# Key groups of eight tiles, the last one of two, in place of fourteen groups of seven, in a two-layer Perceiver kernel

## The chip, the cores and the metric

The kernel runs on one core of a Trainium2 chip. The metric is the device time of one execution in microseconds (us), the median of several runs. Five engines work side by side and meet only at semaphores: TensorE (PE, matrix products), VectorE (DVE), ScalarE (ACT), GpSimd (POOL) and SyncE (SP), which issues the transfers.

## The reference, cut to what matters

Two layers run over 128 latent queries of width 256. Each begins with cross attention of 16 heads of 16 dimensions over the same 12544 context rows:

```python
k = ctx @ Wk + bk;  v = ctx @ Wv + bv          # 12544 x 256, per layer
s = (layernorm(x) @ Wq + bq) . k / 4           # 16 heads, 128 x 12544
s = s + (mask - 1) * 10000                     # layer 0 alone
x = softmax(s) . v                             # then Wo in layer 1
```

Behind it stand a small linear attention and feed-forward parts in layer 0, a recurrent mixing and a convolution in layer 1. They work on 128 rows and are not touched by the change, except that key and value sections of the next layer are placed between their steps.

## The kernel before, in words

The 12544 keys are 98 tiles of 128. A group ("block" in the names) is TILES = 7 tiles, 896 keys, and a layer has NB = 14 groups. The softmax is computed with a running maximum per group: all scores of a group are first computed in short precision (bf16) to find a bound of each head's maximum, then once more in fp32, tile by tile, with that bound taken off ahead of the exponent.

For each head and each half of a group there is one *maxima product*, q_high times k_high, of HALF = 448 columns (`product`), so 32 a group, and VectorE reduces each to one column (`maximum`: in layer 0 with the mask added, L946, in layer 1 without, L949). `chain` makes the running maximum of them, three small operations (L965, L968, L975). Keys and values of a group are projected in *sections*: four key sections of 448 columns (`keys_in`, L1332) and four value sections of 2, 2, 1 and 2 tiles (`values_in`, L1317).

All engines follow one order, written out tile by tile. On TensorE a tile is: `scores` (bias products L1395, then L1399), maxima products "behind the scores", `weigh` (L1418: the probabilities of the tile before times its values, added up in ps_out over a group), maxima products "behind the weighing", a key or value section, and maxima products "ahead". These belong to the next group or the one after. The three counts stand in `count_at`, with SCORED_AT and WEIGHED_AT. On VectorE the order is: the ahead pair of the tile before, the first scored maximum, in layer 0 the addition of the mask to half of the scores (`bias_first`, L1007), the other maxima. ScalarE takes the other half of the scores out of PSUM (L669), GpSimd adds the mask to it (`add_bias`, L514), ScalarE makes the exponents (L676; L681 in layer 1) and takes the sections out of PSUM (L636, L643).

PSUM has eight banks: four for scores (ps_scores), two for maxima (ps_max), one for sections and for one maxima product of a tile (ps_proj), one for the weighed sums (ps_out). `max_bank` and MAX_BANK say which product goes where. `proj_free` lets TensorE wait until the last reader of ps_proj is through. `lent` hands the first scores bank to other work once the tile's scores are read.

Between groups the maxima are turned by TensorE (`turn_max`, L1435) and become rows of the bias product, and the sums of the group behind are copied, turned (`turn_sums`, L1429) and added to acc (`add_sums`, L998). The last group of a layer has no maxima left to make and borrows ps_max for every second tile (`is_last`). In layer 1 the first two groups are split in two stages each, so that work can begin early.

## Time and profile before

| | |
|---|---|
| median of 3 runs | 1016.34 us (1014.98 to 1018.03) |
| the profiled execution | 1017.67 us, span 1015.9 us |
| TensorE busy | 975.3 us (96% of the span) |
| VectorE, ScalarE, GpSimd busy | 735.7, 677.9, 434.4 us |
| granted clock of TensorE, mean of the core | 0.994 |

The span is the time from the first to the last recorded instruction; the metric has a little more around it. A busy time is a sum over the whole span, and the stages differ: GpSimd works in layer 0 and hardly at all later. The middle of the span, some 50 us between the layers, is a chain of short steps.

### The profile page before, as it was taken

The numbers are of one execution on the slowest core, as the hardware profiler recorded it, in microseconds if no ns is written. First come the engines' busy times: TensorE is split into PE (matmuls) and PEld (weight loads), VectorE is DVE, ScalarE is ACT, GpSimd is POOL, SyncE is SP. The second block draws the span as 40 slices with busy tenths as digits, with TensorE's granted clock in tenths as the row PEclk, the third lists the DMA queues.
The fourth block names the chain that finished last, engine by engine and source line by source line (L and its number), as shares of the span: only waits on it lengthen the run. The fifth ranks groups of instructions, "written<-read, shape, count | busy, mean of one in ns | idle before, by whom it ended". The sixth has DMA issues, their size and how long they took to land.

```text
span 1015.9 us, 37764 instructions
## 1 busy us (share of the span) xinstructions
PE 975.3 (96%) x16380; PEld 599.1 (59%) x16381; DVE 735.7 (72%) x1719; ACT 677.9 (67%) x963; POOL 434.4 (43%) x396
## 2 busy tenths in 40 slices
PE   8899999999999999999887899999999999999987
PEld 3356555655565655656563566666666666666666
DVE  5788888888888888887547776655665655666466
ACT  2777887787787878787563556656566665656653
POOL 4369898899888889884100100111111010100000
PEclk9999999999999999999999999999999999999999
DMA  8411122012201222014014001111001111000000
GB/s 325 135 35 54 64 75 73 23 56 75 75 22 56 74 76 67 10 57 165 1 39 159 2 4 37 39 38 39 23 19 38 39 39 39 2 3 3 2 2 5
DMA packets 15829, 53.11 MB, mean 52 GB/s; under 512 B 4400, under 2 KB 6064, under 8 KB 14768
## 3 DMA queue, kind: packets, MB, share of 16 engines
q1 hardware_dynamic: 15664, 50.70, 14.5%
q8 instruction: 129, 2.11, 0.9%
q14 instruction: 36, 0.29, 0.1%
HBM read 50.56 MB, written 0.13 MB: 50 GB/s over the span
## 4 chain that ended last, share of the span: by engine, by line
PE 76%; issue 7%; ACT 6%; DVE 6%; POOL 4%; DMA 1%; SPq 0%; POOLq 0%; DVEq 0%; ACTq 0%
PE ps_out L1418 14%; PE ps_scores L1399 14%; PE ps_proj L1317 13%; PE ps_proj L1332 11%; PE ps_max L1339 7%; POOL probs L514 4%; PE ps_scores L1395 4%; PE ps_scores L1317 3%; ACT probs L681 2%; ACT probs L676 2%; PE ps_scores L1429 1%; ACT probs L669 1%; DVE tile_max L949 1%; DMA bq<-in_L_xattn_bq 1%; PE ps_scores L1332 1%
## 5 line engine op out<-in xcount | busy, mean ns | idle before, releaser
L949 DVE TENSOR_REDUCE tile_max<-ps_max 128x1 f32<-128x448 f32 x339 | 198.7, 619 | 138.3 <-PE ps_max L1339 130.7
L946 DVE CUSTOM_DVE_ANT_0 unread<-ps_max,masks 128x448 bf16<-128x448 f32 x367 | 215.2, 621 | 57.7 <-PE ps_max L1339 56.1
L514 POOL TENSOR_TENSOR probs<-probs,masks 128x512 f32<-128x512 f32 x182 | 229.9, 1285 | 58.5 <-ACT probs L669 57.3
L681 ACT ACTIVATE probs<-ps_scores 128x1024 f32<-128x1024 f32 x193 | 187.3, 1021 | 78.8 <-PE ps_scores L1399 78.7
L676 ACT ACTIVATE probs<-probs 128x1024 f32<-128x1024 f32 x196 | 207.6, 1059 | 37.2 <-DVE probs L1007 28.4
L1399 PE MATMUL ps_scores<-q_pad,k_full 32*128 32x256 f32 x3088 | 230.4, 375 | 0.0
L1418 PE MATMUL ps_out<-probs,values 128*32 128x128 f32 x6272 | 222.1, 278 | 3.5 <-ACT probs L676 3.1
L1418 PEld LDWEIGHTS ps_out<-probs,values 128*32 128x32 f32 x6272 | 157.0, 110 | 63.1 <-issue 44.4
L1399 PEld LDWEIGHTS ps_scores<-q_pad,k_full 32*128 32x128 f32 x3088 | 191.5, 185 | 0.5
L1339 PE MATMUL ps_max<-k_high,q_high 32*128 32x448 bf16 x710 | 162.1, 358 | 7.9 <-DVE tile_max L949 4.4
L1332 PE MATMUL ps_proj<-ctx_t,wk 128*32 128x448 f32 x1552 | 166.2, 546 | 0.2 <-DVE tile_max L946 0.2
L505 POOL CAST k_high<-k_full 128x896 bf16<-128x896 f32 x55 | 51.2, 934 | 237.2 <-ACT k_full L636 205.6
L1317 PE MATMUL ps_proj<-wv,ctx_t 128*32 128x256 f32 x2400 | 144.4, 381 | 0.1
L1339 PEld LDWEIGHTS ps_max<-k_high,q_high 32*128 32x128 bf16 x710 | 42.4, 91 | 144.6 <-issue 68.4
L1007 DVE TENSOR_TENSOR probs<-ps_scores,masks 128x1024 f32<-128x1024 f32 x91 | 111.1, 1221 | 1.3 <-PE ps_scores L1399 1.3
L643 ACT COPY values<-ps_proj 128x512 f32<-128x512 f32 x75 | 43.9, 586 | 98.0 <-PE ps_proj L1317 98.0
L1395 PE MATMUL ps_scores<-max_rows,minus 32*128 32x512 bf16 x772 | 104.2, 380 | 4.8 <-ACT max_rows L655 1.7
L1317 PEld LDWEIGHTS ps_proj<-wv,ctx_t 128*32 128x32 f32 x2400 | 72.9, 110 | 53.0 <-issue 6.4
L669 ACT COPY probs<-ps_scores 128x512 f32<-128x512 f32 x182 | 96.8, 586 | 0.3
L520 POOL TENSOR_TENSOR max_step<-max_wide 128x16 f32<-128x16 bf16 x30 | 7.4, 247 | 204.6 <-DVE max_wide L975 204.6
L636 ACT ACTIVATE k_full<-ps_proj,bk 128x448 f32<-128x448 f32 x97 | 61.0, 629 | 36.8 <-PE ps_proj L1332 35.4
L1332 PEld LDWEIGHTS ps_proj<-ctx_t,wk 128*32 128x32 f32 x1552 | 42.6, 110 | 56.0 <-issue 51.1
(304 smaller groups left out, 927.4 us busy)
## 6 DMA issues: line engine op xcount, KB each, us to landing
ctx_t<-in_ctx_t SPq DMA_DIRECT2D x27, 896.0 KB, 5.4
masks<-in_mask_n SPq DMA_DIRECT2D x14, 448.0 KB, 3.5
masks<-in_mask_t SPq DMA_DIRECT2D x14, 448.0 KB, 3.6
room_w<-in_L_attn_f_w SPq DMA_DIRECT2D x2, 1024.0 KB, 8.7
room_w<-in_L_ffn_w SPq DMA_DIRECT2D x2, 1024.0 KB, 7.1
room_w<-in_L_ffn_w_gate SPq DMA_DIRECT2D x1, 1024.0 KB, 10.6
room_w<-in_L_ffn_w_up SPq DMA_DIRECT2D x1, 1024.0 KB, 12.8
room_w<-in_L_ffn_w_down SPq DMA_DIRECT2D x1, 1024.0 KB, 14.8
```

What stands on the lines that cost most here:

```text
L514: nc.gpsimd.tensor_tensor(p, p, three(mask_t[m % 2], TILES)[:, t, :].unsqueeze(1).to_broadcast([P, 4, P]), ALU.add).then_inc(sig("bias_add ...
L676: nc.scalar.activation(prob(T, half), prob(T, half), ACT.Exp).then_inc(sig(f"exp_done{half}"), 1)
L681: nc.scalar.activation(prob(T, half), scores_half(T, half), ACT.Exp).then_inc(sig(f"exp_done{half}"), 1)
L946: ins = v.tensor_tensor_reduce(unread[:, j % 2, :], max_bank(m, j)[:, 0:HALF], mask_n[m % 2][:, HALF * half:HALF * (half + 1)], 1.0, -3e38 ...
L949: ins = v.tensor_reduce(tile_max[:, h, half:half + 1], max_bank(m, j)[:, 0:HALF], AX_X, ALU.max)
L1007: v.tensor_tensor(prob(T, 0).rearrange("p (h q) -> p h q", h=8), ps_scores[:, 0:2, :].rearrange("p a (h q) -> p (a h) q", q=P), three(mask ...
L1317: last = mm(bank[32 * g:32 * (g + 1), D * (t - at.start):D * (t - at.start + 1)], ctx_t[m % 3][:, c, keys], wv[l][:, c, :], start=(c == 0) ...
L1332: last = mm(bank[32 * g:32 * (g + 1), 0:HALF], wk[l][:, c, dims], ctx_t[m % 3][:, c, HALF * half:HALF * (half + 1)], start=(c == 0), stop= ...
L1339: mm(bank[:, 0:HALF], q_high[rows, c, zz, :], k_high[m % 2][rows, c, HALF * half:HALF * (half + 1)], start=True, stop=True).then_inc(sig(" ...
L1395: mm(banks[g], minus16[rows, :], max_rows[stage(m, t) % 2][rows, :], start=True, stop=True)
L1399: last = mm(banks[g][:, D * c:D * (c + 1)], k_full[m % 3][rows, c, P * t:P * (t + 1)], q_pad[rows, c, :], start=False, stop=True, skip_gro ...
L1418: last = mm(ps_out[VW * g:VW * (g + 1), P * c:P * (c + 1)], values[m % 2][:, t, h, :], prob(T, half)[:, P * o:P * (o + 1)], start=(in_stag ...
```

## The change

A group is now GT = 8 tiles, 1024 keys, and a layer has NG = 13 groups: twelve of eight tiles and a last one of two (98 = 12 x 8 + 2). Each maxima product and each key section has 512 columns, a whole PSUM bank. Per tile there are four maxima products: two behind the scores, two ahead, and none behind the weighing, except at the start of each layer. Each tile has one section, key sections at even tiles, value sections of two tiles at odd ones. The last group has 16 products and two key sections of 256 columns and one value section. The context is laid out tile by tile in memory.

The turns move too. The sums are turned into ps_out, where they came from, right behind the scored maxima of the second tile; the section of that tile then stands ahead of the weighing. The maxima are turned in both layers in the last tile, behind the weighing, into the lent scores bank; in layer 0 they were turned into ps_proj ahead of the weighing. The running maximum is made in the seventh tile, ahead of the last. The tiles with borrowed banks (`lone`) are now the last six of the twelfth group and the two of the thirteenth. The ternary weights of the last feed-forward part use the room of a context buffer, and the GpSimd makes four pieces of weights in a group in place of three.

```diff
-TILES = 7
+TILES = 1
 KB = TILES * P
 NB = SK // KB
-HALF = KB // 2
+GT = 8
+GK = GT * P
+NG = -(-NB // GT)
+HALF = GK // 2
...
-        SCORED_AT = ((2, 1, 2, 1, 2, 1, 1), (2, 2, 2, 2, 2, 2, 2))
-        WEIGHED_AT = ((0, 2, 0, 2, 0, 2, 2), (0, 2, 0, 2, 0, 0, 0))
...
+        SUMS_AT, WEIGHTS_AT = 1, 2
+        CHAIN_AT, ROWS_AT = 6, 7
...
             elif m == 0:
-                now = (1, 2, 2) if t == WEIGHTS_AT else (2, 2, 2) if t < LAST_AT else (1, 2, 0) if t == LAST_AT else now
-            elif n + 1 < NB and t <= LAST_AT:
-                now = (first, middle, 2 if t < LAST_AT else 0)
-            if n + 2 < NB and m != NB:
-                ahead = (0, 0, 2) if t == LAST_AT else (first, middle, 2) if t > LAST_AT else ahead
+                now = (2, 2, 2) if t < 3 else (2, 0, 2) if t < CHAIN_AT else (2, 0, 0) if t == CHAIN_AT else now
+            elif n + 1 < NG and size(m + 1) < GT:
+                now = ((2, 0, 2), (2, 0, 2), (2, 0, 0))[t] if t < 3 else now
+            elif n + 1 < NG and t <= CHAIN_AT:
+                now = (2, 0, 2 if t < CHAIN_AT else 0)
+            if n + 2 < NG and m != NG:
+                ahead = (0, 0, 2) if t == CHAIN_AT else (2, 0, 2) if t > CHAIN_AT else ahead
...
         KEYS_AT = {0: 0, 2: 1, 4: 2, 6: 3}
-        VALUES_AT = {1: 0, 3: 1, 5: 3}
-        LENT_VALUES_AT = {5: 2}
+        VALUES_AT = {1: 0, 3: 1, 5: 2, 7: 3}
...
             def projections(m, t):
-                if t in LENT_VALUES_AT and values_in_block(m + 1):
-                    values_in(m + 1, LENT_VALUES_AT[t], lent(m, t))
-                if rowed(m, t) and m >= NB:
+                if rowed(m, t):
                     turn_max(rowed(m, t), lent(m, t))
...
-                        if rowed(m, t) and m < NB:
-                            proj_free(("max_copied", rowed(m, t) + 1))
-                            turn_max(rowed(m, t))
-                        if sums_turned_in(m, t) and is_last(m):
-                            proj_free(("acc_added", stage(m, t)))
-                            turn_sums(stage(m, t) - 1)
+                        if sums_turned_in(m, t):
+                            turn_sums(stage(m, t) - 1, ps_out)
+                            projections(m, t)
+                            pe.wait_ge(sig("acc_added"), stage(m, t))
```

The first place is on TensorE, the second tile of a group in layer 0. Before, one product stands behind the scores (L1339), and behind the weighing (L1418) come two more, the turn of the sums and the value section:

```order
L1395 MATMUL ps_scores<-max_rows,minus 128x512 x4
L1399 MATMUL ps_scores<-q_pad,k_full 128x256 x8
L1339 MATMUL ps_proj<-k_high,q_high 128x448
L1418 MATMUL ps_out<-probs,values 32x128 x16
L1339 MATMUL ps_max<-k_high,q_high 128x448 x2
L1429 MATMUL ps_scores<-ident,out_t 128x128 x4
L1317 MATMUL ps_proj<-wv,ctx_t 32x256 x16
L1339 MATMUL ps_max<-k_high,q_high 128x448 x2
```

The same tile after (L1425 and L1429 are the scores, L1375 the maxima, L1459 the turn, L1353 the values, L1448 the weighing):

```order
L1425 MATMUL ps_scores<-max_rows,minus 128x512 x4
L1429 MATMUL ps_scores<-q_pad,k_full 128x256 x8
L1375 MATMUL ps_proj<-k_high,q_high 128x512
L1375 MATMUL ps_max<-k_high,q_high 128x512
L1459 MATMUL ps_out<-ident,out_t 128x128 x4
L1353 MATMUL ps_proj<-wv,ctx_t 32x256 x16
L1448 MATMUL ps_out<-probs,values 32x128 x16
L1375 MATMUL ps_max<-k_high,q_high 128x512 x2
```

The middle pair is gone, the turn goes to ps_out, and the weighing has moved behind the section. The second place is again on TensorE, the last tile of a group in layer 0, before:

```order
L1395 MATMUL ps_scores<-max_rows,minus 128x512 x4
L1399 MATMUL ps_scores<-q_pad,k_full 128x256 x8
L1339 MATMUL ps_max<-k_high,q_high 128x448
L1435 MATMUL ps_proj<-ident,max_wide 128x128 x4
L1418 MATMUL ps_out<-probs,values 32x128 x16
L1339 MATMUL ps_max<-k_high,q_high 128x448 x2
L1332 MATMUL ps_proj<-ctx_t,wk 32x448 x8
```

And after, where L1465 is the turn of the maxima:

```order
L1425 MATMUL ps_scores<-max_rows,minus 128x512 x4
L1429 MATMUL ps_scores<-q_pad,k_full 128x256 x8
L1375 MATMUL ps_max<-k_high,q_high 128x512
L1375 MATMUL ps_proj<-k_high,q_high 128x512
L1448 MATMUL ps_out<-probs,values 32x128 x16
L1465 MATMUL ps_scores<-ident,max_wide 128x128 x4
L1353 MATMUL ps_proj<-wv,ctx_t 32x256 x16
```

The turn moved behind the weighing and into ps_scores, a bank that this tile's own scores were in. The third place is on VectorE, around the running maximum of a layer 0 group, after (an ISA row is a maximum, with a read of its result behind it; L1047 adds the mask):

```order
L985 ISA unread,tile_max<-ps_proj,masks 128x512
...
L1047 TENSOR_TENSOR probs<-ps_scores,masks 128x1024
L985 ISA unread,tile_max<-ps_max,masks 128x512
...
L1005 TENSOR_REDUCE block_max<-tile_max 128x16
L1008 TENSOR_SCALAR block_max<-block_max 128x16
L1015 TENSOR_TENSOR max_wide<-block_max,max_wide 128x2x4x2
L985 ISA unread,tile_max<-ps_max,masks 128x512
```

Before, the three operations had the same neighbours, but stood in the sixth of seven tiles, the one with two value sections on TensorE; now they stand in the seventh of eight, a tile with one key section.

## Rows read from the trace of the kernel before

**Rows 1.** The page: the span and the busy times.

```profile
span 1015.9 us, 37764 instructions
...
PE 975.3 (96%) x16380; PEld 599.1 (59%) x16381; DVE 735.7 (72%) x1719; ACT 677.9 (67%) x963; POOL 434.4 (43%) x396
```

**Rows 2.** Timeline of PE (start, length, in us), group starts of both layers.

```profile
171.96 0.57 PE L1395 MATMUL ps_scores<-max_rows,minus 32*128 32x512 bf16 x4
...
204.61 0.57 PE L1395 MATMUL ps_scores<-max_rows,minus 32*128 32x512 bf16 x4
...
738.15 0.56 PE L1395 MATMUL ps_scores<-max_rows,minus 32*128 32x512 bf16 x4
...
769.44 0.56 PE L1395 MATMUL ps_scores<-max_rows,minus 32*128 32x512 bf16 x4
```

**Rows 3.** Groups of instructions by form, DVE: busy us, mean ns, idle before.

```profile
L949 DVE TENSOR_REDUCE tile_max<-ps_max 128x1 f32<-128x448 f32 x339 | 198.7, 619 | 138.3 <-PE ps_max L1339 130.7 <-PE ps_proj L1339 4.6
...
L958 DVE TENSOR_REDUCE tile_max<-ps_scores 128x2 f32<-128x896 f32 x6 | 6.2, 1084 | 1.6 <-PE ps_scores L1339 1.6
```

**Rows 4.** Timeline of PE, the third tile of a group in layer 0.

```profile
181.54 0.36 PE L1339 MATMUL ps_max<-k_high,q_high 32*128 32x448 bf16 x2
...
182.63 0.35 PE L1339 MATMUL ps_proj<-k_high,q_high 32*128 32x448 bf16 x1
...
183.81 1.69 PE L1332 MATMUL ps_proj<-ctx_t,wk 128*32 128x448 f32 x16
185.43 0.36 PE L1339 MATMUL ps_max<-k_high,q_high 32*128 32x448 bf16 x2
```

**Rows 5.** Timeline of DVE, the same tile.

```profile
181.93 0.62 DVE L946 CUSTOM_DVE_ANT_0 unread<-ps_max,masks 128x448 bf16<-128x448 f32 x1 [1.22 <-PE ps_max L1339]
...
183.06 0.62 DVE L946 CUSTOM_DVE_ANT_0 unread<-ps_proj,masks 128x448 bf16<-128x448 f32 x1
...
183.61 1.22 DVE L1007 TENSOR_TENSOR probs<-ps_scores,masks 128x1024 f32<-128x1024 f32 x1
...
184.75 0.61 DVE L946 CUSTOM_DVE_ANT_0 unread<-ps_max,masks 128x448 bf16<-128x448 f32 x1
```

**Rows 6.** Timeline of PE, layer 1, a tile with a middle pair and one without.

```profile
752.46 1.08 PE L1418 MATMUL ps_out<-probs,values 128*32 128x128 f32 x32
753.47 0.36 PE L1339 MATMUL ps_max<-k_high,q_high 32*128 32x448 bf16 x2
753.82 1.93 PE L1317 MATMUL ps_proj<-wv,ctx_t 128*32 128x256 f32 x32
755.68 0.36 PE L1339 MATMUL ps_max<-k_high,q_high 32*128 32x448 bf16 x2
...
757.07 1.08 PE L1418 MATMUL ps_out<-probs,values 128*32 128x128 f32 x32
757.97 0.57 PE L1332 MATMUL ps_proj<-ctx_t,wk 128*32 128x448 f32 x4
```

**Rows 7.** Timeline, layer 1: DVE reads ps_proj, PE's weight load waits for it.

```profile
659.28 0.61 DVE L949 TENSOR_REDUCE tile_max<-ps_proj 128x1 f32<-128x448 f32 x1
...
659.95 0.35 PEld L1317 LDWEIGHTS ps_proj<-wv,ctx_t 128*32 128x32 f32 x9 [0.25 <-DVE tile_max L949]
```

**Rows 8.** Timeline of DVE, the running maximum of a layer 0 group.

```profile
198.52 0.19 DVE L965 TENSOR_REDUCE block_max<-tile_max 128x16 f32<-128x32 f32 x1
...
200.35 0.62 DVE L946 CUSTOM_DVE_ANT_0 unread<-ps_max,masks 128x448 bf16<-128x448 f32 x1
```

**Rows 9.** Timeline of PE, layer 1, the last tile of a group.

```profile
766.36 1.08 PE L1418 MATMUL ps_out<-probs,values 128*32 128x128 f32 x32
767.46 0.40 PE L1435 MATMUL ps_scores<-ident,max_wide 128*128 128x128 bf16 x4
```

**Rows 10.** The page, costliest groups: GpSimd's mask additions.

```profile
L514 POOL TENSOR_TENSOR probs<-probs,masks 128x512 f32<-128x512 f32 x182 | 229.9, 1285 | 58.5 <-ACT probs L669 57.3
```

**Rows 11.** Timeline of PE, two tiles of the last group of layer 0.

```profile
480.72 0.39 PE L1395 MATMUL ps_max<-max_rows,minus 32*128 32x512 bf16 x2
...
483.54 0.40 PE L1395 MATMUL ps_scores<-max_rows,minus 32*128 32x512 bf16 x4
```

490 lines of the change are left out of this document (256 added, 234 removed).

## The prediction

> **What bounds the kernel now.** I read the page first: the profiled execution lasts 1015.9 us in its span, and TensorE is busy for 96% of it [rows 1]. Then I cut the two attention layers into groups by the first bias product of each (L1395). They repeat to 0.05 us: seven tiles take 32.65 us in layer 0 (171.96 to 204.61) and 31.29 us in layer 1 (738.15 to 769.44) [rows 2]. That is 4.66 and 4.47 us a tile, and 196 tiles are some 890 us of the span. So the question is how long a group of eight takes. The total of columns that TensorE streams is the same before and after; what can change is drains between kinds of work, and who waits for whom inside a tile.
>
> A plain tile of layer 0 is read in two timelines. On TensorE [rows 4]: the pair of maxima products made ahead starts at 181.54 (call it 0), the two scored products at +1.09, the key section at +2.27, the next tile at +3.89. On VectorE [rows 5]: the ahead pair is read from +0.39, the scored product in ps_proj from +1.52, the mask addition from +2.07, the last maximum from +3.21. The reader is to see how close they run: VectorE lets go of ps_proj 0.67 us after it begins to read it (659.28 to 659.95, where TensorE did wait for it) [rows 7], which here is +2.19, and TensorE comes for the bank at +2.27. TensorE is ahead by a margin of 0.08 us.
>
> **The change, part by part.**
>
> *Wider maxima.* VectorE takes 619 ns for 448 columns and 1084 ns for 896 [rows 3], so 1.04 ns a column, and 64 more columns cost 0.07 us. It starts one every 0.55 us now [rows 5], hence every 0.62 us after. A product of TensorE streams 64 columns more at 2.4 GHz, 0.03 us.
>
> *The plain tile after.* VectorE begins the ahead pair at 0.39 + 0.03 = 0.42, is through it at 0.42 + 2 x 0.62 = 1.66, and lets go of ps_proj at 1.66 + 0.67 + 0.07 = 2.40. TensorE would arrive at 2.27 + 0.03 = 2.30. The margin of 0.08 turns into a wait of 0.10, in every tile, in both layers (layer 1's reductions have the same cadence within 10 ns). Behind the wait stand the section and all of the next tile. A key section lasts 1.62 us (183.81 to 185.43) [rows 4]; its 64 columns more are 14% of it, 0.21, so 1.83. A value section of two tiles lasts 1.86 us (753.82 to 755.68) [rows 6]. Tiles are then 4.23 (keys) and 4.26 us (values). In layer 0 the other loop closes at nearly the same point: mask addition at 1.66 + 0.62 = 2.28, last maximum 1.14 us later (183.61 to 184.75) at 3.42, bank free by about 3.42 + 0.74 = 4.16. It just fits. The bounds: a wait of 0 (if the read starts 0.1 earlier than I work out) to 0.15.
>
> *What is no longer there.* Middle pairs, between weighing and projection: a weighing followed by a section takes 0.90 us (757.07 to 757.97), one with a pair between 1.36 us (752.46 to 753.82) [rows 6], so each costs 0.46. Layer 1 has two in seven tiles, layer 0 four, and the one-tile value section into ps_scores is gone. This is a real saving of TensorE, some 0.13 us a tile in layer 1 and 0.26 in layer 0. Here a rule of the Trainium skill points the same way.
>
> The page "VectorE: DVE Perf Modes", section "The TRN2 errata — SBUF-src ops pay a fixed extra latency per instruction", advises tiles of at least 512 elements so that the fixed part is paid less often. The rows agree on a fixed part: 0.55 us of cadence less 448 x 1.04 ns is 0.08 us, and 96 instructions fewer (896 to 800) would be 7.7 us of VectorE. By the rows above this total is not what decides, by the rule it would be; it has its own chance below.
>
> *Turning the sums (second tile of a group).* They now go through ps_out, right behind the scored maxima, and the value section stands ahead of the weighing. The section still wants ps_proj at 2.40, so it ends at 4.26, and the weighing before an ahead pair takes 1.01 us (752.46 to 753.47) [rows 6]: 5.27 us. The wait for the addition into acc is covered by the section. Uncovered it is about half a microsecond; that happens at the two places with no section in that tile, the end of each layer.
>
> *Turning the maxima (last tile).* In layer 0 this went to ps_proj before the weighing and waited for nothing of its tile. Now it goes into lent ps_scores, behind the weighing, and waits for that tile's mask addition. Worse, the running maximum (L965, L968, L975) is made in the tile before, behind that tile's last maximum, and VectorE has it in front of the next ahead pair: from 198.52 to the next read at 200.35 it is 1.83 us [rows 8]. It used to lie in the longest tile, with two value sections; now it lies in a plain one. It starts at about 3.42 + 0.72 = 4.14 and ends between 4.9 (if GpSimd is idle behind its addition, which is likely for a part, since it waits for this very result) and 5.97. I take 5.6, which is 1.35 into the last tile. Two ahead maxima, one scored, then the mask addition (1.22 us): 1.35 + 3 x 0.62 + 1.22 = 4.43, to TensorE 4.5. Turn 0.40 [rows 9], section 1.86: the last tile of a layer 0 group is 6.7 us, between 5.9 and 7.0. TensorE alone would need 1.40 + 0.90 + 0.40 + 1.86 = 4.6. In layer 1 there is no mask: weighing 1.10 us with its wait for the exponents (766.36 to 767.46) [rows 9], so 1.40 + 1.10 + 0.40 + 1.86 = 4.76.
>
> *The groups.* Layer 0: 4 x 4.24 + 2 x 4.27 + 5.27 + 6.7 = 37.5 us, against 32.65 x 8/7 = 37.3: +0.2. Layer 1: 4 x 4.23 + 2 x 4.26 + 5.27 + 4.76 = 35.5, against 35.8: -0.3.
>
> *The sum, in us.* First maxima of layer 0, VectorE bound: 32 x 0.07 = 2.1, and larger sections, +2.6. First group of layer 0: both scored maxima there are read ahead of the mask, the second in ps_proj, so the section comes 0.62 later in five tiles, +3.1 (0 if earlier waits already cover it). Ten steady groups of layer 0: +2.0 (-6 to +7). Close of layer 0: before, the last seven tiles have no sections and take 2.82 us (480.72 to 483.54) [rows 11]; now the lone tiles begin at the third tile of the group before last, and the key sections of layer 1's first group (1.83) stand among them. I estimate that a third of their time is hidden, and with the uncovered sum +3.3. The middle chain between the layers: covered, 0, at most +2 if wider sections end later than the chain's waits. Layer 1: first two groups, with 80 maxima of the wider kind, +2.7; nine steady groups, -2.6; the tenth has two short key sections where four full ones stood, -2.4; the end with its uncovered sum, +1.2. Together 2.6 + 3.1 + 2.0 + 3.3 - 1.1 = +9.9. The profiled execution had 1017.67 us, so 1027.6; it stands 1.3 above the median of the runs, 1016.34, so for a median **1026 us**.
>
> **The rivals.** (a) *Faster: the turn of the maxima finds its bank free and TensorE runs at its own work.* Then the last tile of a layer 0 group is 4.6, not 6.7: 11 x 2.1 = 23 us less, about 1003. It decides from a wait below roughly 1.2 us, where the sum turns to zero. For it: TensorE's saving is real. Against it: three maxima and a mask addition alone, with no delay by the running maximum, end at 3.5, so the wait is at least 1.2. Chance 0.13. (b) *VectorE's total decides, by the count of its instructions* (the rule above): 1016.3 - 7.7 = 1009. Against it: VectorE already sits idle for products of TensorE, 138.3 us in total ahead of one group of its reductions alone [rows 3]. Chance 0.07. (c) *No change*: the running maximum takes 0.8 us in place of 1.5 (-0.7 x 11 = -8) and the rest stands, 1018. Chance 0.15. (d) *Slower still: GpSimd falls behind.* Its additions take 2 x 1.285 us a tile [rows 10]; with masks, casts and now four pieces of weights a group in place of three it has about 34.5 us of work in 37.5. If its queue slips, the second half of each weighing waits: 0.2 us a tile over 80 tiles is 16, so 1042. Chance 0.1. (e) That the change moves only what it says and the transfers matter: both orders load the same bytes in as long pieces, one group ahead, no chance worth a number. My forecast with its terms as given, 1019.5 to 1034: 0.55.
>
> **How the numbers follow.** A measurement here tells 0.3%, 3 us, so below 1013.3 is faster and above 1019.4 slower. Faster has (a), (b): 0.20. Same: (c) for the most part, 0.14. Slower: the forecast, (d) and the rest, 0.66. The range 1008 to 1037 leaves out most of (a) and the upper half of (d). The likeliest case's own range is 1019.5 to 1034.
>
> **What would show it.** Plain tiles of 4.23 to 4.27 us between first bias products, with VectorE named as the releaser of key and value sections; if they are 4.14, the wait does not exist. Last tiles of layer 0 groups of 6 to 7 us with TensorE idle 1.5 to 2 us ahead of L1465, and in layer 1 of 4.8. A layer 0 group of 37.5 and a layer 1 group of 35.5. L1018-type tiles at the end of layer 0 longer than 2.82 where a key section stands. What would make me wrong above all is the length of the running maximum beside an idle GpSimd, and the estimate for the close of layer 0.

## The result, and the profile after

The changed kernel takes 1027.78 us (median of 4 runs, 1026.18 to 1030.78), the kernel before 1016.52 in the same comparison: a ratio of 1.0114, with a 95% interval of 1.0086 to 1.0143. It is 11 us slower; the forecast was 1026. The profiled execution is the longest of the four, 1030.78 us, and two of the terms below have to be read with that in mind.

The page of the changed kernel: span, busy times, and the chain that ended last.

```profile
span 1029.0 us, 36813 instructions
PE 956.2 (93%) x16058; PEld 585.9 (57%) x16059; DVE 711.0 (69%) x1569; ACT 669.5 (65%) x929; POOL 429.3 (42%) x383
...
PE 72%; DVE 15%; issue 9%; ACT 3%; DMA 1%; POOL 0%; DVEq 0%; SPq 0%; POOLq 0%; ACTq 0%
```

TensorE is busy for 19 us less than before [rows 1], and the span is 13 us longer: what it saves it spends on waiting, and more. VectorE's reductions have their new length (groups of instructions by form, DVE; busy us, mean ns, idle before), against 619 ns [rows 3]:

```profile
L985 DVE CUSTOM_DVE_ANT_0 unread<-ps_max,masks 128x512 bf16<-128x512 f32 x281 | 184.9, 686 | 71.8 <-PE ps_max L1375 70.0 <-PE ps_proj L1375 0.7
L988 DVE TENSOR_REDUCE tile_max<-ps_max 128x1 f32<-128x512 f32 x281 | 183.1, 684 | 145.8 <-PE ps_max L1375 142.4 <-PE ps_proj L1375 2.9
```

A group of eight tiles, by first bias products on PE as in [rows 2]:

```profile
198.33 0.39 PE L1425 MATMUL ps_scores<-max_rows,minus 32*128 32x512 bf16 x2
...
235.98 0.39 PE L1425 MATMUL ps_scores<-max_rows,minus 32*128 32x512 bf16 x2
...
746.78 0.39 PE L1425 MATMUL ps_scores<-max_rows,minus 32*128 32x512 bf16 x2
...
782.02 0.39 PE L1425 MATMUL ps_scores<-max_rows,minus 32*128 32x512 bf16 x2
```

That is 37.65 us in layer 0 (forecast 37.5; eight tiles before were 37.3) and 35.24 in layer 1 (forecast 35.5; before 35.8).

Cut at the same first bias products, the stretches of the two profiled executions stand so (tile numbers run from 0 to 195 through both layers, the last column is the prediction's term):

| stretch | before | after | difference | forecast |
|---|---|---|---|---|
| up to tile 0 | 35.85 | 40.25 | +4.4 | +2.6 |
| tiles 0 to 7, the first group | 41.04 | 44.81 | +3.8 | +3.1 |
| tiles 8 to 87, ten groups | 374.75 | 374.17 | -0.6 | +2.0 |
| tiles 88 to 96, close of layer 0 | 31.90 | 39.14 | +7.2 | +3.3 |
| tile 97 and the middle | 61.77 | 66.24 | +4.5 | 0 |
| tiles 98 to 113, layer 1's first two groups | 76.73 | 76.48 | -0.3 | +2.7 |
| tiles 114 to 185, nine groups | 320.51 | 314.46 | -6.0 | -2.6, and -2.4 for the tenth |
| the rest | 73.37 | 73.45 | +0.1 | +1.2 |
| sum | | | +13.1 | +9.9 |

Some of these stretches hold a drop of TensorE's granted clock to about half, 3.4 us long, in one execution and not in another. After, there is one in tile 7, one in tile 96 and one in tile 99; before, one in tile 0 and two in tiles 99 and 100. Each of the three after costs 1.2 to 1.6 us (tile 7 8.16 for 6.54 us, tile 96 4.02 for 2.83, tile 99 5.85 for 4.29, against kernels below that run the same tile at full clock). Layer 0's ten groups, the middle and layer 1's nine groups have none in either.

**The plain tile.** The third tile of the same group, on PE and on DVE, to be held against [rows 4, 5].

```profile
207.71 0.39 PE L1375 MATMUL ps_max<-k_high,q_high 32*128 32x512 bf16 x2
...
208.81 0.37 PE L1375 MATMUL ps_proj<-k_high,q_high 32*128 32x512 bf16 x1
208.89 0.39 PE L1375 MATMUL ps_max<-k_high,q_high 32*128 32x512 bf16 x1
209.20 1.08 PE L1448 MATMUL ps_out<-probs,values 128*32 128x128 f32 x32
210.11 1.92 PE L1368 MATMUL ps_proj<-ctx_t,wk 128*32 128x512 f32 x16
211.97 0.39 PE L1375 MATMUL ps_max<-k_high,q_high 32*128 32x512 bf16 x2
```

```profile
208.13 0.69 DVE L985 CUSTOM_DVE_ANT_0 unread<-ps_max,masks 128x512 bf16<-128x512 f32 x1 [1.13 <-PE ps_max L1375]
208.75 0.69 DVE L985 CUSTOM_DVE_ANT_0 unread<-ps_max,masks 128x512 bf16<-128x512 f32 x1
209.36 0.69 DVE L985 CUSTOM_DVE_ANT_0 unread<-ps_proj,masks 128x512 bf16<-128x512 f32 x1
209.97 1.22 DVE L1047 TENSOR_TENSOR probs<-ps_scores,masks 128x1024 f32<-128x1024 f32 x1
```

The tile lasts 4.26 us, as forecast. Look at where the second scored product stands. It goes into ps_max, 0.08 behind the first, at +1.18. Its bank is the one that VectorE's first reading frees, and that reading ends when the second begins, at 208.75 or +1.04. The section comes 0.91 behind the weighing, where with no wait it was 0.90 [rows 6]: there is next to nothing for it to wait for. The experiments settle what this means.

**The last tile of a layer 0 group** (DVE, GpSimd, PE; the running maximum before is in [rows 8]).

```profile
228.87 0.19 DVE L1005 TENSOR_REDUCE block_max<-tile_max 128x16 f32<-128x32 f32 x1
229.09 1.17 DVE L1008 TENSOR_SCALAR block_max<-block_max 128x16 f32<-128x16 f32 x1
230.30 0.23 DVE L1015 TENSOR_TENSOR max_wide<-block_max,max_wide 128x16 bf16<-128x16 f32 x1
230.66 0.69 DVE L985 CUSTOM_DVE_ANT_0 unread<-ps_max,masks 128x512 bf16<-128x512 f32 x1
...
232.50 1.22 DVE L1047 TENSOR_TENSOR probs<-ps_scores,masks 128x1024 f32<-128x1024 f32 x1
```

```profile
227.71 2.53 POOL L559 TENSOR_TENSOR probs<-probs,masks 128x512 f32<-128x512 f32 x2
```

```profile
231.42 0.39 PE L1375 MATMUL ps_max<-k_high,q_high 32*128 32x512 bf16 x1 [0.74 <-DVE tile_max L985]
231.73 1.08 PE L1448 MATMUL ps_out<-probs,values 128*32 128x128 f32 x32
233.78 0.40 PE L1465 MATMUL ps_scores<-ident,max_wide 128*128 128x128 bf16 x4 [0.96 <-DVE probs L1047]
234.10 1.93 PE L1353 MATMUL ps_proj<-wv,ctx_t 128*32 128x256 f32 x32
```

The tile begins at 229.21 and lasts 6.77 us (6.48 in the group before it; forecast 6.7). Two waits make it so, 0.74 us for a bank and 0.96 for the mask addition, 1.70 together. VectorE begins the first reading 1.45 us into the tile, held up by L1008, which ends when GpSimd's addition ends, at 230.24. L1008 goes through 1.17, 1.00 and 0.78 us in every three groups, and the last tile with it, through 6.77, 6.68 and 6.47; in the kernel before, the same operation took 0.85 to 0.89.

The section on the chip says that the engines meet only at semaphores. Here VectorE's instruction is stretched by GpSimd's with no semaphore between them.

### The profile page after: what moved, and what is told of

Read it like the earlier page. It is cut to its first block, busy times and chain, and to the rows that moved or that the text cites. A ratio compares the mean times of both kernels' runs of the same rounds, so it can differ in the third digit from the quotient of the medians.

```text
span 1029.0 us, 36813 instructions
## 1 busy us (share of the span) xinstructions
PE 956.2 (93%) x16058; PEld 585.9 (57%) x16059; DVE 711.0 (69%) x1569; ACT 669.5 (65%) x929; POOL 429.3 (42%) x383
## 4 chain that ended last, share of the span: by engine, by line
PE 72%; DVE 15%; issue 9%; ACT 3%; DMA 1%; POOL 0%; DVEq 0%; SPq 0%; POOLq 0%; ACTq 0%
PE ps_proj L1353 15%; PE ps_out L1448 14%; PE ps_proj L1368 12%; PE ps_scores L1429 11%; PE ps_max L1375 7%; DVE tile_max L988 4%; PE ps_scores L1425 3%; DVE probs L1047 2%; DVE unread L985 2%; DVE tile_max L985 1%; DVE probs L1058 1%; PE ps_scores L1368 1%; DVE block_max L1008 1%; ACT probs L725 1%; PE ps_scores L1465 1%
## 5 line engine op out<-in xcount | busy, mean ns | idle before, releaser
L988 DVE TENSOR_REDUCE tile_max<-ps_max 128x1 f32<-128x512 f32 (+1 forms) x293 | 187.8, 673 | 151.4 <-PE ps_max L1375 148.0
L985 DVE CUSTOM_DVE_ANT_0 unread<-ps_max,masks 128x512 bf16<-128x512 f32 (+1 forms) x293 | 189.7, 675 | 77.9 <-PE ps_max L1375 75.9
L1429 PE MATMUL ps_scores<-q_pad,k_full 32*128 32x256 f32 x3072 | 236.1, 376 | 0.0
L1448 PE MATMUL ps_out<-probs,values 128*32 128x128 f32 x6272 | 215.8, 277 | 2.8 <-DVE acc L1038 2.3
L1429 PEld LDWEIGHTS ps_scores<-q_pad,k_full 32*128 32x128 f32 x3072 | 188.0, 185 | 9.0
L1448 PEld LDWEIGHTS ps_out<-probs,values 128*32 128x32 f32 x6272 | 161.9, 110 | 54.2 <-issue 41.9
L1375 PE MATMUL ps_max<-k_high,q_high 32*128 32x512 bf16 (+1 forms) x590 | 155.3, 380 | 22.0 <-DVE tile_max L985 11.2
L1353 PE MATMUL ps_proj<-wv,ctx_t 128*32 128x256 f32 x2752 | 167.4, 384 | 6.3 <-DVE tile_max L985 3.3
L1368 PE MATMUL ps_proj<-ctx_t,wk 128*32 128x512 f32 (+1 forms) x1360 | 159.1, 585 | 1.2 <-DVE tile_max L985 1.1
L550 POOL CAST k_high<-k_full 128x1024 bf16<-128x1024 f32 (+1 forms) x51 | 50.4, 990 | 202.0 <-ACT k_full L680 180.4
L1375 PEld LDWEIGHTS ps_max<-k_high,q_high 32*128 32x128 bf16 x590 | 37.7, 91 | 154.4 <-issue 71.9
L1353 PEld LDWEIGHTS ps_proj<-wv,ctx_t 128*32 128x32 f32 x2752 | 81.1, 110 | 62.9 <-DVE tile_max L985 6.7
L1425 PE MATMUL ps_scores<-max_rows,minus 32*128 32x512 bf16 x768 | 109.7, 381 | 5.8 <-ACT max_rows L700 1.8
L1047 DVE TENSOR_TENSOR probs<-ps_scores,masks 128x1024 f32<-128x1024 f32 x90 | 109.7, 1219 | 0.0
L680 ACT ACTIVATE k_full<-ps_proj,bk 128x512 f32<-128x512 f32 (+1 forms) x85 | 57.1, 671 | 33.6 <-PE ps_proj L1368 33.5
L1368 PEld LDWEIGHTS ps_proj<-ctx_t,wk 128*32 128x32 f32 x1360 | 36.6, 109 | 57.1 <-issue 48.7
```

Source lines behind the costliest of these rows:

```text
L985: ins = v.tensor_tensor_reduce(unread[:, j % 2, 0:width(m)], max_bank(m, j)[:, 0:width(m)], mask_n[m % 2][:, half_cols(m, half)], 1.0, -3e ...
L988: ins = v.tensor_reduce(tile_max[:, h, half:half + 1], max_bank(m, j)[:, 0:width(m)], AX_X, ALU.max)
L1047: v.tensor_tensor(prob(T, 0).rearrange("p (h q) -> p h q", h=8), ps_scores[:, 0:2, :].rearrange("p a (h q) -> p (a h) q", q=P), three(mask ...
L1353: last = mm(bank[32 * g:32 * (g + 1), D * (t - at.start):D * (t - at.start + 1)], ctx_t[m % 3][:, t, c, keys], wv[l][:, c, :], start=(c == ...
L1368: last = mm(bank[32 * g:32 * (g + 1), 0:width(m)], wk[l][:, c, dims], ctx_t[m % 3][:, 4 * half:min(4 * half + 4, size(m)), c, :], start=(c ...
L1375: mm(bank[:, 0:width(m)], q_high[rows, c, zz, :], k_high[m % 2][rows, c, half_cols(m, half)], start=True, stop=True).then_inc(sig("max_rea ...
```

## The experiments

All ratios are against the kernel before, measured beside it on the same chip; the kernels are not all on one chip. "Tile" is from first bias product to first bias product.

### Which reading sets the plain tile

The edit of the first two, in both forms of the reduction (here layer 1's):

```diff
- ins = v.tensor_reduce(tile_max[:, h, half:half + 1], max_bank(m, j)[:, 0:width(m)], AX_X, ALU.max)
+ cut = 512 - 448 if width(m) == HALF else 0       # 512 - 384 in the second
+ ins = v.tensor_reduce(tile_max[:, h, half:half + 1], max_bank(m, j)[:, cut:width(m)], AX_X, ALU.max)
```

> The changed kernel, but VectorE reads 448 of the 512 columns of each maxima product, as many as in the kernel before, while TensorE streams all 512. 64 columns in each half are left out of the maxima; so that nothing overflows, layer 0's exponentials are taken of a tenth of their argument, on the same tiles. Theory (the release of ps_proj by VectorE sets the plain tile, 0.10 us behind TensorE): the wait ahead of the sections is gone, plain tiles fall from 4.26 to 4.16 us in layer 0 and from 4.22 to 4.12 in layer 1, the last tile of a layer 0 group by 0.2, the first maxima by 2: 1027.8 - 160 x 0.1 - 2 - 2 = about 1008 us. Rival (the tile is as long as TensorE's own wider products and sections): plain tiles stay at 4.22 to 4.26 and only the start and the last tiles gain, about 1023 us.

1012.31 us, ratio 0.9962 (0.9948 to 0.9975). Plain tiles 4.16 us in layer 0 and 4.15 in layer 1. The ten groups of layer 0 take 369.45 us and the nine of layer 1 310.35, 4.7 and 4.1 less. Of the 15 us won, 9 are in these groups. Against a kernel that runs tiles 7 and 99 at full clock (the one that spares GpSimd, below), the first group gives 1.7 and layer 1's first two 2.2. The gain is under the 20 us expected, because only 56 of the 80 tiles in layer 0's ten groups and 52 of the 72 in layer 1's nine are plain. TensorE's own products are as wide as in the changed kernel, so the rival falls: 0.10 us of the plain tile in layer 0 and 0.07 in layer 1 are VectorE's reading.

> As the kernel in which VectorE reads 448 of the 512 columns, but it reads 384 (128 columns in each half are left out of the maxima; layer 0's exponentials are of a tenth of their argument). Theory (a plain tile waits for VectorE's release of ps_proj only while that release is later than TensorE's arrival): with 448 columns the plain tiles came down to 4.15 to 4.16 us, TensorE's own work, and stay there; only what VectorE bounds by itself, the first maxima (2 us), the last tiles of layer 0 (0.2 each) and the first two groups of layer 1 (3 us), shrinks again: 1012.3 - 8 = about 1004 us. Rival (plain tiles follow VectorE's total all the way): as large a step again as the first, 1027.8 to 1012.3, hence about 997 us, with plain tiles near 4.08.

1004.47 us, ratio 0.9890 (0.9873 to 0.9906). The plain tiles stay at 4.14 and 4.15. So there is an end to it, and at 448 columns TensorE is at its own work. The rest of the gain is, as expected, where VectorE bounds by itself.

> The other half alone, in the kernel before: TensorE's products keep 448 columns, but VectorE's reductions go over 512 elements (256 columns of the bank, read twice; the rest is left out of the maxima, and layer 0's exponentials are of a tenth of their argument). No section, no order and no bank is changed. Theory: VectorE lets go of ps_proj at +2.19 + 0.21 = +2.40, and TensorE, which comes at +2.27, waits 0.13 us in most of 196 tiles, and layer 0's tiles with six maxima grow by up to 0.4: slower by 20 to 40 us, 1036 to 1056. Rival (VectorE has room, TensorE's own work decides): the first maxima cost 2 us and the rest nothing, at most 1020.

```diff
+ ins = v.tensor_reduce(tile_max[:, h, half:half + 1],
+     max_bank(m, j)[:, 0:256].unsqueeze(1).to_broadcast([P, 2, 256]), mybir.AxisListType.XY, ALU.max)
```

1030.95 us, ratio 1.0144 (1.0126 to 1.0163): 15 us slower, between the two numbers, far from "nothing" and under the 20 that I wanted. Its plain tiles in layer 1 are 3.98 for 3.91 us: 0.07, not 0.13. A reading of 448 columns is 0.07 shorter than one of 512, so this is the price of one reading. The ps_proj theory has three in its sum. Layer 0 is less even. The first and fifth tiles of a group are 4.08 for 4.06 and 4.13 for 4.05, but the third, the one that the prediction was read from, is 4.21 for 3.99. There VectorE's last reading begins at +3.36, not +3.21, the second product of the next pair waits for its bank, and the section already stood 0.09 late. So the loop through the mask addition closes in this tile, which in the changed kernel, as predicted, it does not. The second tile became 0.25 us shorter; no run was made to explain that. That, and the rows of the plain tile above, raised the question of the bank, and the last experiment puts it:

```diff
  for k, j in ahead:
-     maximum(k, j)
+     maximum(k, j, whole=(k, j) == ahead[0])      # 512 columns; all other readings 448
```

> As the kernel in which VectorE reads 448 of 512 columns, but the first reading of each pair made ahead keeps its 512; the other three of a tile are 448 (64 columns of each left out of the maxima; layer 0's exponentials are of a tenth of their argument). It tells two banks apart. Theory of the prediction (TensorE waits at the section for ps_proj, the third reading of a tile): ps_proj is let go 0.14 us earlier, two readings of the three being shorter, so plain tiles are 4.15 to 4.16 us and the whole is as with 448 throughout, 1012 to 1014 us. Rival, formed from the traces (TensorE waits at the second scored product, for the bank of ps_max that the first reading of the pair made ahead frees, at about +1.17 us against an arrival at +1.09): that reading alone sets the tile, so layer 1's plain tiles stay at 4.22 and layer 0's at 4.22, 0.04 less than 4.26; layer 1's nine steady groups stay at 314.5 us (310.4 with 448 throughout), and the whole is about 1012.3 + 8 x 9 x 0.07 + 80 x 0.06 = 1022 us.

1017.11 us, ratio 1.0011 (0.9999 to 1.0023). Plain tiles are 4.22 or 4.23 in layer 0 and 4.22 in layer 1, and the nine groups of layer 1 take 313.65 us: with three of four readings shortened, nearly nothing came back there. The whole is 5 us under the rival's number, for the most part because I had counted all 80 and 72 tiles of the groups where 56 and 52 are plain. A plain tile of layer 0 in this kernel and one in the kernel with 448 columns throughout (PE):

```profile
201.27 0.39 PE L1378 MATMUL ps_max<-k_high,q_high 32*128 32x512 bf16 x2
...
202.45 0.38 PE L1378 MATMUL ps_max<-k_high,q_high 32*128 32x512 bf16 x1
...
205.50 0.39 PE L1378 MATMUL ps_max<-k_high,q_high 32*128 32x512 bf16 x2
```

```profile
199.14 0.39 PE L1378 MATMUL ps_max<-k_high,q_high 32*128 32x512 bf16 x2
...
200.26 0.38 PE L1378 MATMUL ps_max<-k_high,q_high 32*128 32x512 bf16 x1
...
203.30 0.39 PE L1378 MATMUL ps_max<-k_high,q_high 32*128 32x512 bf16 x2
```

The second scored product stands at +1.18 when the first reading is whole, as in the changed kernel, and at +1.12 with 448 columns. From there to the next tile they take 3.05 and 3.04. Over all plain tiles of both layers its median place behind the first bias product is 1.16 to 1.17 with the first reading whole and 1.09 to 1.10 with 448 columns, the 0.07 by which layer 1's tiles differ. The bank of ps_max that the first reading frees sets the plain tile, and ps_proj does not: it adds 0.03 to 0.04 in layer 0 (4.26 against 4.22) and nothing in layer 1. Its wait is there, but on the weight loads, ahead of the products. The first of the section comes at +2.40 in the changed kernel and at +2.30 with the first reading whole (PEld; the plain tile shown for the changed kernel, and the one shown just above), while the section's first product moves by only 0.01:

```profile
210.11 0.16 PEld L1368 LDWEIGHTS ps_proj<-ctx_t,wk 128*32 128x32 f32 x8
```

```profile
203.57 0.23 PEld L1371 LDWEIGHTS ps_proj<-ctx_t,wk 128*32 128x32 f32 x8
```

In one tile of a group my mechanism does hold: the second tile, whose section stands ahead of the weighing and so comes for ps_proj early, is 5.14 us in layer 0 of the changed kernel, 5.04 with 448 columns, 4.97 with 384, and 5.04 with the first reading whole.

### What the last tile of a layer 0 group waits for

```diff
- ins = v.tensor_scalar(block_max[:, :], block_max[:, :], 1 / MASK_SCALE, -1 / MASK_SCALE, ALU.mult, ALU.add)
+ ins = v.scalar_tensor_tensor(out=block_max[:, :], in0=block_max[:, :], scalar=1 / MASK_SCALE,
+                              in1=shift[:, :], op0=ALU.mult, op1=ALU.add)
```

> The changed kernel, with one instruction of the running maximum (L1008, a two-constant operation on 128x16 of SBUF) in another form, scalar times in0 plus a tile of constants. In the trace it lasts 0.17 us when GpSimd is idle and up to 1.17 us, to the very end of GpSimd's addition, when GpSimd works. Theory: the wait belongs to that form, and in the last tile of a layer 0 group the delay of VectorE falls from 1.35 to some 0.4 us; the turn of the maxima and the tile end 0.9 us earlier, last tiles 6.6 to 5.7, 11 x 0.9 = -10: about 1018 us. Rival 1 (any VectorE operation there waits for GpSimd): no change, 1028. Rival 2 (the turn waits for the mask addition for another reason): the running maximum is shorter but the last tile stays 6.6, 1028.

1029.30 us, ratio 1.0131 (1.0111 to 1.0152): no change. The new form waits as long as the old one (DVE), so the first rival holds as far as these two forms go.

```profile
225.09 1.17 DVE L1009 SCALAR_TENSOR_TENSOR block_max<-block_max,shift 128x16 f32<-128x16 f32 x1
```

I had changed one kind of operation that meets GpSimd for another. In the same trace VectorE's reductions and mask additions, with one operand in PSUM, run beside GpSimd's additions at their usual 0.69 and 1.22 us; so does the reduction just ahead (L1005 in the changed kernel), 0.19 us with SBUF alone as its one input. The Trainium skill, page "SBUF — State Buffer", section "SBUF: two separate sides", says that VectorE and GpSimd share a pair of ports under an exclusive lock, held for a whole instruction, and that a VectorE operation with two SBUF inputs asks for it too, against a GpSimd operation that reads SBUF. By that page my new form could not have helped; the 1.17 us agree.

Then GpSimd's side, made small in tile 6 alone:

```diff
- nc.gpsimd.tensor_tensor(p, p, three(mask_t[m % 2], GT)[:, t, :].unsqueeze(1).to_broadcast([P, 4, P]),
+ n = 1 if t == CHAIN_AT else P
+ nc.gpsimd.tensor_tensor(p[:, :, 0:n], p[:, :, 0:n], three(mask_t[m % 2], GT)[:, t, 0:n].unsqueeze(1).to_broadcast([P, 4, n]),
```

> The changed kernel, but in tile 6 of each layer 0 group GpSimd adds the mask to one column in place of 128 of each head (the mask of 127 of 128 queries is left out there, in the half that GpSimd adds). GpSimd is then idle when VectorE makes the running maximum. Theory: L1008 lasts 1.17 us because GpSimd's addition runs, whatever its form; without it it lasts 0.2, the last tile comes down from 6.6 to 5.6, and 11 groups give 10 us: about 1017 to 1019. Rival 1 (L1008 is as long for another reason): no change, 1028. Rival 2 (the last tile waits for something else than VectorE's mask addition): L1008 short, the tile still 6.6, 1028.

1020.51 us, ratio 1.0045 (1.0029 to 1.0062), 7.3 us less than the changed kernel. Timelines of GpSimd, DVE and PE at the end of the same group:

```profile
222.36 0.40 POOL L560 TENSOR_TENSOR probs<-probs,masks 128x4 f32<-128x4 f32 x2
```

```profile
223.76 0.17 DVE L1009 TENSOR_SCALAR block_max<-block_max 128x16 f32<-128x16 f32 x1
```

```profile
227.59 0.40 PE L1466 MATMUL ps_scores<-ident,max_wide 128*128 128x128 bf16 x4 [0.96 <-DVE probs L1048]
```

The instruction falls from 1.17 to 0.17 us, with the same operands; that it lasts because GpSimd works is shown. The last tile falls from 6.77 to 5.92 (6.48 to 5.92 in the group before), and ten groups from 374.17 to 367.30. The wait for the bank is down to 0.2 us. The wait of 0.96 ahead of the turn is unchanged, as it must be: it is for the mask addition of that tile, three reductions behind the tile's start even when nothing delays VectorE.

> The changed kernel, but in layer 0 the turn of the maxima goes into ps_proj ahead of the weighing, as in the kernel before. For it the last tile of a group has no scored maxima, and tiles 3 and 5 have one more between weighing and section. Theory (2 us of each last tile are the wait for the bank that the mask addition frees): last tiles fall from 6.6 to 4.3, the two tiles with an extra maximum grow by 0.35 each, so a group is 37.6 - 1.6 = 36.0 and ten or eleven of them give 16 to 18 us: 1010 to 1012. Rival (the time of the last tile is VectorE's own work with the running maximum in it, whatever bank is asked for): last tile stays near 6, the two extras cost what they cost, 1028 to 1034.

```diff
+ EXTRA_AT = (3, 5)
...
- now = (2, 0, 2 if t < CHAIN_AT else 0)
+ now = (2, int(m < NG and t in EXTRA_AT), 2 if t < CHAIN_AT else 0)
...
- ahead = (0, 0, 2) if t == CHAIN_AT else (2, 0, 2) if t > CHAIN_AT else ahead
+ ahead = (0, 0, 2) if t == CHAIN_AT or t > CHAIN_AT and m < NG else (2, 0, 2) if t > CHAIN_AT else ahead
...
+ if rowed(m, t) and m < NG:
+     proj_free(("max_copied", rowed(m, t) + 1))
+     turn_max(rowed(m, t))
```

1015.28 us, ratio 0.9995 (0.9985 to 1.0005): 12.5 us faster than the changed kernel, level with the one before. The last tile is 4.46 us. PE in that tile and the next:

```profile
223.93 0.40 PE L1470 MATMUL ps_proj<-ident,max_wide 128*128 128x128 bf16 x4
...
225.15 1.91 PE L1358 MATMUL ps_proj<-wv,ctx_t 128*32 128x256 f32 x32
...
229.59 0.65 PE L1453 MATMUL ps_out<-probs,values 128*32 128x128 f32 x16 [0.45 <-ACT probs L720]
```

So 2.3 us were won in the last tile, as expected. How much of that is the turn's and how much that of the two readings (1.2 us of VectorE) that left this tile was not taken apart. The price was higher than expected: each extra maxima product made its tile 0.60 longer (4.85), not 0.35, and the first tile of the next group waits 0.45 us for exponents. A group is 36.55 us. The close of layer 0 is 1.9 us shorter, of which 1.2 is the drop of the clock in tile 96 that this execution does not have.

An attempt at the 0.45, and two more arrangements of the extras, all with the moved sections of the next part in them:

> The kernel with the early turn and the four moved sections, and one step of ScalarE's order changed: in the last tile of a layer 0 group the copy of the turned maxima stands between the two copies for GpSimd's half, not ahead of both. In the trace of the early turn the first tile of a group is 4.72 us, not 4.26, because its weighing waits 0.45 us for the exponents of the half that GpSimd adds to; ScalarE had waited for the turn with both copies queued behind. Theory: GpSimd starts 1.2 us earlier, the wait of 0.45 is gone, eleven groups give 5 us: about 1011 us. Rival (the exponents are late for another reason, or the section then waits for the copy of the maxima as long): 1015 to 1016, no change.

1015.74 us, ratio 0.9990 (0.9982 to 0.9999). The first tile falls from 4.71 to 4.48, the last rises from 4.46 to 4.70: the section waits as long for the copy of the maxima as the weighing did for the exponents. The rival was right.

> As the kernel with the split copies, but layer 0's two extra maxima stand as a pair between weighing and section of tile 3, not one each in tiles 3 and 5. In the trace each single one makes its tile 0.60 us longer (4.26 to 4.86) and the next one 0.12 shorter. If the drain is paid per place, the pair costs 0.6 to 0.7 in one tile and saves 0.3 us a group, 3 us in all; if VectorE bounds a tile with six maxima and a mask addition (6 x 0.62 + 1.14 = 4.86), the same as now or 0.2 us a group less: 1008 to 1011 us.

1032.55 us, ratio 1.0157 (1.0143 to 1.0171). Neither number was near. Tile 3 of a group lasts 6.33 us in six of layer 0's ten groups, where each of the two tiles with one extra had 4.85, 6.18 and 7.17 in two, and 7.80 in the other two. One of those two by stretches (core, then busy time and count of each engine; the granted clock stands behind POOL):

```profile
208.30:210.80 2.50, 2.50 (x61) 1.89 (x57) 2.10 (x7) 2.50 (x5) 2.50 (x3) 1.00 0.02 7
210.80:212.40 1.60, 0.36 (x5) 0.07 (x1) 1.60 (x4) 0.89 (x2) 1.60 (x2) 1.00 0.00 0
212.70:216.00 3.30, 3.30 (x33) 1.40 (x32) 0.88 (x4) 0.14 (x1) 1.47 (x2) 0.55 0.00 0
```

And the same stretch and section one group later:

```profile
250.70:252.30 1.60, 0.37 (x5) 0.07 (x1) 1.60 (x4) 0.89 (x2) 1.60 (x2) 1.00 0.00 0
252.60:254.50 1.90, 1.90 (x33) 0.94 (x33) 0.89 (x4) 0.15 (x1) 1.46 (x2) 1.00 0.00 0
```

In all ten the second product of the pair waits for the reading behind the mask addition, 1.19 to 1.25 us; that is most of what the pair costs. In the two longest the value section that follows takes 3.4 us in place of 1.9, at a granted clock of 0.55 of full speed, near the lower of its two levels, 1.2 GHz. The wait alone does not explain the drop, since the same wait leaves the clock at 1.00 in the other groups.

> As the kernel with the split copies, but the two extra maxima are a third one behind the scores of tiles 3 and 5. There is then no added change between kinds of work on TensorE, only 0.21 us of streaming, of which 0.10 is the wait for ps_proj that ends anyway; but VectorE reads one more behind the mask addition, so the pair ahead of the next tile may wait for its bank. If the first decides, a tile costs 0.1 to 0.2 in place of 0.5, 0.6 us a group: about 1005 us. If the bank decides, 0.4 to 0.6 a tile, no change: 1011 us.

1016.51 us, ratio 1.0005 (0.9994 to 1.0016). Tiles 3 and 5 are 4.85 us, to the hundredth what they are with the extra product in the other place. That is the number expected if the bank decides; the wait for it shows as 0.23 us ahead of the third product.

### What the middle costs

Four sections are taken out of the chain between the layers, and stand in layer 1's first group:

```diff
- if t in KEYS_AT and k < BLOCKS and k not in (NG + 1, NG + 2) and KEYS_AT[t] < key_units(k):
+ if t in KEYS_AT and k < BLOCKS and k != NG + 1 and KEYS_AT[t] in range(2 * (k == NG + 2), key_units(k)):
...
- if t in VALUES_AT and k < BLOCKS and k not in (NG, NG + 1) and VALUES_AT[t] < value_units(k):
+ if t in VALUES_AT and k < BLOCKS and k != NG and VALUES_AT[t] in range(2 * (k == NG + 1), value_units(k)):
```

> The changed kernel, with four sections moved out of the chain between the layers: the key sections 2 and 3 of layer 1's third group and the value sections 2 and 3 of its second, now in tiles 4 to 7 of layer 1's first group, where TensorE waits some 1.3 us a tile for VectorE's maxima. Theory (the middle is 4.5 us longer because sections of the chain stand on the path, and the price that I put at zero is TensorE's): the middle falls by 3.4 us (1.4 + 1.0 + 1.0, from where the next product's data were ready), the first two groups of layer 1 grow by at most 1: 1027.8 - 2.5 = about 1025. Rival (the chain's other engines set the middle, and sections are hidden there): no change in the middle, 1028 to 1030.

1027.88 us, ratio 1.0119 (1.0100 to 1.0137). The middle did shrink, from 66.24 to 63.80 us, and layer 1's first two groups grew from 76.48 to 79.37: moved, not saved. Both stretches of this execution hold a drop of the clock, so the next kernel gives the cleaner numbers. Half of the theory holds (the sections of the middle are on the path), and half falls (they are not hidden in the first group).

> Both: the turn of the maxima ahead of the weighing in layer 0, and the four sections moved out of the middle. If the two gains are independent: 1015.3 - 2.5 = 1012.8 us, 0.3% below the kernel before.

1015.79 us, ratio 0.9993 (0.9979 to 1.0006), with a middle of 63.17 and first groups of 77.44 us, where the kernel that only spares GpSimd has 74.88: 3.1 us given in the one, 2.6 taken in the other, all at full clock. The 1012.8 us expected did not come. No version that still computes the whole result beats the kernel before by more than 0.1%.

## Why the prediction was right, and where it was not

**Plain tiles, 4.23 to 4.27: right in size (4.26, 4.22), wrong in the bank.** The step that failed is "The margin of 0.08 turns into a wait of 0.10", at ps_proj. The arithmetic of the release is right (2.40), but TensorE meets an earlier wait: the second scored product wants the bank of the first reading. That reading begins about +0.42, hands over at +1.04, and the product follows at +1.18; in the kernel before the same steps gave +1.07. Having been delayed there by 0.07, TensorE comes to ps_proj later, and hardly waits a second time. Both mechanisms are "VectorE's reading got longer than TensorE's lead". Their sizes came out alike, 0.10 on paper and 0.07 to 0.10 measured, which is luck, so the total could not tell them apart; the run with the first reading whole did. The prediction also said what would show it, VectorE named as the releaser of the sections: in the rows of the plain tiles, products and weight loads alike, it is not.

**Last tile of a layer 0 group, 6.7: right.** It measured 6.48 and 6.77, with the running maximum ending beside GpSimd's addition as argued. VectorE is free for its readings 1.45 us into the tile (230.66 behind 229.21) where 1.35 was forecast, and the turn starts at 4.57 (233.78) where 4.5 was. The idle time forecast ahead of L1465, 1.5 to 2 us, is split: 0.74 at the bank and 0.96 at L1465. Rival (a) falls with these 1.70 us, and rival (c) too: GpSimd made idle in that tile is (c)'s case, and at 1020.5 it is a little dearer than the 1018 that I gave it. The second tile, 5.14 and in layer 1 5.10 (5.27), and layer 1's last, 4.79 (4.76), are near.

**Groups.** Layer 0's ten gave -0.6 in place of +2.0, layer 1's nine -6.0 in place of -5.0. Both are a quarter of a microsecond or less a group.

**Close of layer 0, +3.3: mis-sized, +7.2.** I let a third of each key section in a lone tile be hidden. First bias products of tiles 91 to 93:

```profile
474.41 0.39 PE L1425 MATMUL ps_max<-max_rows,minus 32*128 32x512 bf16 x2 [0.50 <-DVE tile_max L985]
...
477.24 0.40 PE L1425 MATMUL ps_scores<-max_rows,minus 32*128 32x512 bf16 x4 [0.36 <-DVE probs L1058]
...
481.66 0.39 PE L1425 MATMUL ps_max<-max_rows,minus 32*128 32x512 bf16 x2
```

A lone tile is 2.83 us (as before [rows 11]) and one with a section 4.42: of 1.83 us only 0.24 is hidden. Three such sections are 1.1 us over my term. More came from what I had not seen. The turn of the maxima stands in this stretch too, and there it waits for both mask additions, and the next bias for its copy (PE); tile 95, which holds both waits, is 5.44 us, not 2.83:

```profile
492.79 0.40 PE L1465 MATMUL ps_scores<-ident,max_wide 128*128 128x128 bf16 x4 [1.41 <-DVE probs L1058]
494.35 0.61 PE L1425 MATMUL ps_scores<-max_rows,minus 32*128 32x512 bf16 x4 [1.17 <-ACT max_rows L700]
```

With the early turn tile 95 is 3.04 us. Tile 96 is 4.02 us for another reason, a granted clock of 0.58 in it; in two kernels with the same tile 95 but full clock it is 2.83. Five of the seven kernels with the long tile 95 show this drop, and none of the five with the early turn, so it may come of the waits; no run isolates that. And tile 88 ends with a wait of 1.75 us of the short last block's first products for GpSimd's cast of its keys; no run takes that one away.

**The middle, "covered, 0, at most +2": the step that failed outright, +4.5.** A stretch of the chain of waits there:

```profile
539.23 1.73 PE ps_out L1329 x8
540.96 1.73 PE ps_max L1329 x8
542.68 1.73 PE ps_out L1329 x8
```

Three value sections in a row are on the path. Eight tiles need four value sections of two tiles where seven needed three and a short one of 0.86 us; the chain of before has the short one twice, so +1.74. Four key sections are 1.72 for 1.50 us, +0.9. The end of the layer, with its uncovered sum, is +0.9 (I had counted this with the close), and layer 1's first maxima, pairs of 1.22 for 1.08 us, +1.0. These four are the 4.5, by adding up rows. The chain of waits of before has such sections on the path already; I took the middle for covered without reading it there. The run with moved sections shows 2.4 to 3.1 us of it.

**The start and the first groups.** The profiled execution has +4.4 and +3.8, but part is this execution's. Tile 7, the first row from the changed kernel, the second from the one that spares GpSimd, whose tiles 0 to 6 are the same to the hundredth:

```profile
76.90:85.10 8.20, 6.63 (x100) 3.57 (x100) 3.89 (x10) 4.32 (x7) 4.66 (x4) 0.79 0.34 112
```

```profile
75.30:81.80 6.50, 4.93 (x96) 3.06 (x92) 3.67 (x9) 4.32 (x7) 4.51 (x4) 1.00 0.25 76
```

At a granted clock of 0.79 the tile is 1.6 us longer. Tile 99 has the same (5.85 us at 0.71 against 4.29 at 1.00), and the start is at 37.85 to 38.86 us in eight other kernels that begin alike. Without these 5 us or so the terms are some +2.5 (forecast +2.6), +2.2 (+3.1) and -1.9 (+2.7). The kernel before has such drops too (tile 0 at 0.73, tiles 99 and 100 at about 0.7), and no execution of it without them was traced. If its two in tiles 99 and 100 cost up to 1.6 us each, as those after do, the last term is anywhere from -1.9 to +1.3, so its sign is open. It is under the forecast either way. The width costs there about what I said (2.2 us came back with 448 columns, at full clock in both); what the new order of these two groups saves was not tried. The profiled execution after is 3.0 us above the median of its runs; the one before, 1.3. That is the gap between +13.1 in the two profiles and +11.3 in the medians.

**Rivals (b) and (d).** (b), the total by count of instructions: 96 fewer of them gave nothing. VectorE's busy time fell by 25 us and the kernel became slower; what matters is when one reading ends. (d), GpSimd falling behind: in the plain tile above the weighing is one row of 1.08 us, with no wait for the exponents of GpSimd's half.

The total was right partly because errors cancelled, which is luck: by the table, -2.6 in layer 0's groups, -3.0 in layer 1's first two and -1.1 at the end against +3.9 at the close and +4.5 in the middle. Of the 3.9, 1.2 is the drop of the clock in tile 96.

## What to carry to other kernels

When two engines hand banks back and forth, write down for every bank the time at which it is freed and the time at which it is wanted, and look for the first one that is short; a later one that is short on paper may be covered by the wait at the first. Making both sides' pieces wider moves such margins by the difference of their costs (here 0.07 against 0.03 us), in every tile. And a step that a change moves is to be priced at its new place, with what is late there: the turn of the maxima cost 0.40 us where its bank was free, and 0.40 with a wait of 0.96 ahead of it one weighing later. And where a clock can drop in one execution and not in the next, compare a stretch with every kernel that runs it, not with one.

## What the runs showed of the chip

- A VectorE instruction of 0.17 us with its operands in SBUF lasted up to 1.17 us beside GpSimd's additions, in two forms, and 0.17 again when GpSimd had little to do. The time shows as the instruction's own length, not as a wait. The order of the program put it there only once in eight tiles, and sparing it gave 7 us.
- An extra maxima product of 512 columns makes a tile of layer 0 0.60 us longer (4.26 to 4.85) and the next 0.12 shorter; its streaming at 2.4 GHz is 0.21.
- TensorE's granted clock fell from full speed to 0.55 behind a stretch of 1.6 us in which it was busy for 0.36, and the section that followed took 1.5 us longer than elsewhere, more than the wait of 1.25 ahead of it. It did so in two groups of ten; behind the same stretch in the group after, it stayed at 1.00. The waits of 0.74 and 0.96 us in the last tiles of the changed kernel's ten groups leave the clock at 1.00, but its tile 7 and, in the run with the first reading whole, one last tile (8.18 us for 6.3 to 6.4) had a drop.
